# An image kernel on one core: second attention in 9 chunks of 512 queries, exchanges in the scores' PSUM ring, products for two steps at once

**Profiler page.** The page is one execution under the profiler, slowest core; times in us unless marked ns, Lnnn a source line. Parts: engine busy times, 40 slices in busy tenths (PEclk is TensorE's granted clock), DMA queues, the critical chain, the costliest instruction groups (busy, mean ns, idle before and its releaser), DMA issues.

```text
span 451.6 us, 7184 instructions
## 1 busy us (share of the span) xinstructions
PE 385.2 (85%) x2467; PEld 269.8 (60%) x2467; DVE 362.0 (80%) x555; ACT 253.8 (56%) x583; POOL 296.5 (66%) x253
## 2 busy tenths in 40 slices
PE   1897997688888899866769998899999999999996
PEld 1686885577776668766535664455555554555442
DVE  5876239899999989999958766888888888888833
ACT  2365454367656667764435487555565656554672
POOL 4625234999999978999432006667766786668661
PEclk9889898699999999998999989999999999999999
DMA  4000710800001010100000000000000000000000
GB/s 130 0 1 0 110 42 0 121 30 24 23 1 46 2 46 1 47 0 2 1 0 1 0 0 2 0 7 7 0 6 5 6 2 4 7 5 1 6 5 10
DMA packets 3155, 7.94 MB, mean 18 GB/s; under 512 B 752, under 2 KB 1136, under 8 KB 2960
## 3 DMA queue, kind: packets, MB, share of 16 engines
q1 hardware_dynamic: 3120, 7.49, 7.6%
HBM read 1.47 MB, written 0.59 MB: 5 GB/s over the span
## 4 chain that ended last, share of the span: by engine, by line
PE 49%; DVE 32%; issue 11%; ACT 4%; POOL 2%; DMA 1%; SPq 0%; DVEq 0%; ACTq 0%; POOLq 0%
PE ps L689 10%; PE ps L632 9%; DVE yb L1053 9%; PE ps L672 6%; DVE small L1059 4%; PE ps L421 3%; PE ps L532 3%; DVE es L1166 3%; DVE small L1145 3%; DVE rsum L1099 3%; PE ps L557 3%; DVE yb L1086 2%; PE ps L442 2%; PE ps L659 2%; PE ps L650 2%
## 5 line engine op out<-in xcount | busy, mean ns | idle before, releaser
L1145 DVE TENSOR_REDUCE small<-ps 128x1 f32<-128x512 f32 (+1 forms) x180 | 109.5, 633 | 29.1 <-PE ps L632 28.4
L905 ACT ACTIVATE ex<-ps 128x384 f32<-128x384 f32 x216 | 91.4, 495 | 56.6 <-PE ps L672 56.2
L402 POOL TENSOR_TENSOR es<-ex 128x384 f32<-128x384 f32 x58 | 60.2, 1039 | 76.5 <-PE ps L691 44.5
L632 PE MATMUL ps<-kst,qst 96*128 96x512 f32 (+1 forms) x180 | 73.1, 429 | 1.8 <-DVE small L1145 1.3
L364 POOL TENSOR_SCALAR prob<-prob,small 128x576 f32<-128x576 f32 x36 | 55.3, 1536 | 21.4 <-DVE small L1066 21.4
L689 PE MATMUL ps<-ex,vst 128*32 128x384 f32 x432 | 60.9, 497 | 7.8 <-DVE es L1166 7.4
L557 PE MATMUL ps<-yb,gt 120*128 120x120 f32 (+2 forms) x360 | 51.3, 290 | 18.8 <-DVE yb L1086 18.2
L405 POOL TENSOR_TENSOR es<-es,ex 128x384 f32<-128x384 f32 x58 | 60.1, 1037 | 4.5
L557 PEld LDWEIGHTS ps<-yb,gt 120*128 120x128 f32 x360 | 44.4, 194 | 30.9 <-DVE yb L1086 24.8
L383 POOL TENSOR_TENSOR rsum<-rsum,prob 128x576 f32<-128x576 f32 x36 | 57.2, 1591 | 7.2 <-DVE rsum L1099 5.8
L691 PE MATMUL ps<-es,wts 128*32 128x384 f32 x144 | 60.0, 498 | 0.0
(11 more groups left out here) (143 smaller groups left out, 616.5 us busy)
## 6 DMA issues: line engine op xcount, KB each, us to landing
prob<-prob SPq DMA_DIRECT2D x12, 252.0 KB, 2.8
mrest<-mst SPq DMA_DIRECT2D x6, 144.0 KB, 5.7
wts<-in_w SPq DMA_DIRECT2D x1, 857.5 KB, 6.5
mst<-mst SPq DMA_DIRECT2D x4, 192.0 KB, 4.6
x<-in_x SPq DMA_DIRECT2D x2, 288.0 KB, 4.4
out<-res SPq DMA_DIRECT2D x12, 48.0 KB, 1.5
wh<-wl SPq DMA_DIRECT2D x4, 108.0 KB, 3.9
wrst<-wl SPq DMA_DIRECT2D x6, 36.0 KB, 2.2
```

Source lines behind the costliest of these rows:

```text
L402: own(nc.gpsimd.tensor_tensor(v, ex[:, k % EX], ex[:, (k + 1) % EX], ALU.add))
L632: mm(ps[:, k % 2, 0:MAXU[u][1]], qst[b][0:96, q0:q0 + P], kst[b][0:96, MAXU[u][0]:MAXU[u][0] + MAXU[u][1]], start=True, stop=True).then_in ...
L905: A(ex[:, k % EX], ps[:, 3 + k % 4, 0:CH], ACT.Exp).then_inc(S["s_exp"], 1)
L1145: V.reduce_max(mx[:, n % 2, t, u:u + 1], ps[:, k % 2, 0:MAXU[u][1]], AX.X).then_inc(S["a_max"], 1)
```

**Timings so far.**

| what | value |
|---|---|
| time, median of 3 runs | 454.52 us (452.49 to 455.31) |
| time of the profiled execution | 453.39 us |
| its span | 451.6 us |
| mean granted TensorE clock | 0.965 |
| busy in the whole span: PE, DVE, ACT, POOL | 85%, 80%, 56%, 66% |
| busy from 320 to 350 us: PE, DVE, ACT, POOL | 28.64, 25.61, 17.11, 20.94 of 30 us |
| granted clock from 320 to 350 us | 1.00 |
| from the last matmul of x1 to the first scores | 235 to 273 us |

**Task.**

```python
def _L1_conv_ref(x, Wq, bq, Wk, bk, Wv, bv):
    b, c, h, w = x.shape
    n = h * w
    q = _conv1x1(x, Wq, bq).reshape(b, c, n)
    k = _conv1x1(x, Wk, bk).reshape(b, c, n)
    v = _conv1x1(x, Wv, bv).reshape(b, c, n)
    scores = jnp.einsum('bci,bcj->bij', q, k)
    attn = jax.nn.softmax(scores, axis=-1)
    out = jnp.einsum('bcj,bij->bci', v, attn)
    return out.reshape(b, c, h, w)

x = x + _L0_conv_ref(_gn(x), ...)   # contextual attention, deconvolution, convolution
x = x + _L1_conv_ref(_gn(x), Wq, bq, Wk, bk, Wv, bv)
```

**Patch.** The queries of both images are taken as one row of 4608 in 9 chunks of 512 (the fifth has 256 of each image, so its matmuls come in two segments). A unit is now two matmuls of 384 keys into two banks with one VectorE maximum over 768, 12 units a chunk. Units own banks 0 to 3; scores, the row of maxima, the sums to queries and the sums back share a ring of 3 banks (4 to 6), each exchange in a step of its own behind that step's scores. The products with v are issued for two steps at once, and GpSimd makes the sums of all steps but three of the last chunk. `max_parts` has no copies on its way to the rows any more. The projections come in pairs of 384 (12 instead of 24), and the first chunk's maxima are found between them; the normalisation of x1 comes in three parts. The chunk's output is 128 partitions wide and stored by 4 DMAs; x1 is brought to that layout by 12 DMAs.

```diff
+QW = 512
+NQ = B * N // QW
+IT = QW // P
 GROUP = 3
 STEPS = JT // GROUP
-NK = NCH * B * STEPS
-SUM_DVE = 5
-EX = 12
+NK = NQ * STEPS
+EX = 15
+ES = 4
 O_LAG = 2
-UNITS = 15
-
-
-UNITS_AT, UNITS_AHEAD = [2, 2, 3, 3, 2, 3], 5
+
+
+UW = 2 * CH
+UT = N // UW
+UNITS = IT * UT
+UNITS_AHEAD = 4
 PARTS_AT, ROW_AT = 4, 5
 
-COPY_AT, TOQ_AT, BACK_AT = 1, 3, 4
-MAXU = [(0, 512), (512, 512), (1024, 512), (1536, 512), (2048, 256)]
+COPY_AT, TOQ_AT, BACK_AT = 6, 3, 4
 
...
+            for n in (0, NQ // 2, NQ // 2 + 1):
+                for b, q0, c0, w in segments(n):
+                    k = 1 if n == NQ // 2 else NQ // 2
+                    for t in range(w // P):
+                        r = slice(C * (t + c0 // P), C * (t + c0 // P) + C)
+                        src = x1[C * b:C * b + C, q0:q0 + w * k].rearrange("p (n t j) -> p n t j", n=k, j=P)
+                        sp.dma_start(x1q[r, n:n + k], src[:, :, t]).then_inc(S["x1_rows"], 16)
+            for n in range(NQ):
+                sp.wait_ge(S["o_done"], n + 1)
+                for b, q0, c0, w in segments(n):
+                    for t in range(w // P):
+                        r = slice(C * (t + c0 // P), C * (t + c0 // P) + C)
+                        sp.dma_start(out_d[b].rearrange("c h w -> c (h w)")[:, q0 + P * t:q0 + P * t + P],
+                                     res[r, n % 2]).then_inc(S[f"out_done{n % 2}"], 16)
+            sp.wait_ge(S["out_done0"], 16 * IT * ((NQ + 1) // 2))
+            sp.wait_ge(S["out_done1"], 16 * IT * (NQ // 2))
 
...
-                if step >= 2:
-                    pool.wait_ge(S["o_mm"], step - 1)
+                if step >= ES:
+                    pool.wait_ge(S["o_mm"], (step - ES) // 2 + 1)
                 pool.wait_ge(S["s_exp"], k + 2)
-                v = es[:, step % 2]
+                v = es[:, step % ES]
                 own(nc.gpsimd.tensor_tensor(v, ex[:, k % EX], ex[:, (k + 1) % EX], ALU.add))
                 own.wait()
...
             pe.wait_ge(S["x1_ready"], NCH * B)
             pe.wait_ge(S["pv_copied"], NT)
             pe.wait_ge(S["tr_copied"], NT)
             def project(m):
 
-                b, which, c = m // (2 * NCH), m // NCH % 2, m % NCH
-                if m >= 4:
-                    pe.wait_ge(S["proj_done"], m - 3)
-                if m in (0, NCH // 2):
-                    pe.wait_ge(S["g1_low"], 1 + (m > 0))
-                for part in range(2):
-                    last = mm(ps[0:SR, 3 + m % 4, 0:CH], split("wq" if which else "wk", b, part),
-                              gst1[:, CH * c:CH * c + CH], start=(part == 0), stop=(part == 1))
+                b, which, i, bank = PAIRS[m]
+                for h in range(2):
+                    for part in range(2):
+                        c0 = UW * i + CH * h
+                        last = mm(ps[0:SR, bank + h, 0:CH], split("wq" if which else "wk", b, part),
+                                  gst1[:, c0:c0 + CH], start=(part == 0), stop=(part == 1))
                 last.then_inc(S["proj_mm"], 1)
 
...
-            def max_scores(n, i):
-
-                b, c = divmod(n, NCH)
-                t, u = divmod(i, 5)
-                k = 15 * n + i
+            def max_scores(k):
+
+                n, i = divmod(k, UNITS)
+                t, u = divmod(i, UT)
+                b, q0 = queries_of(n, t)
                 if k >= 2:
                     pe.wait_ge(S["a_max"], k - 1)
-                q0 = CH * c + P * t
-                mm(ps[:, k % 2, 0:MAXU[u][1]], qst[b][0:96, q0:q0 + P], kst[b][0:96, MAXU[u][0]:MAXU[u][0] + MAXU[u][1]],
-                   start=True, stop=True).then_inc(S["a_mm"], 1)
+                for h in range(2):
+                    last = mm(ps[:, 2 * (k % 2) + h, 0:CH], qst[b][0:96, q0:q0 + P],
+                              kst[b][0:96, UW * u + CH * h:UW * u + CH * h + CH], start=True, stop=True)
+                last.then_inc(S["a_mm"], 1)
+
+            def bank_free(place):
+
+                if place < 3:
+                    pe.wait_ge(S["proj_low"], SECOND_LOWS - (place < 2))
+                    return
+                kind, i = RING[place - 3]
+                if kind == "scores":
+                    pe.wait_ge(S["s_exp"], i + 1)
+                elif kind == "row":
+                    pe.wait_ge(S["m_row"], i + 1)
+                elif kind == "queries":
+                    pe.wait_ge(S["ot_norm"], i + 1)
+                else:
...
             def scores(n, j):
 
-                b, c = divmod(n, NCH)
                 k = JT * n + j
                 if j == 0:
                     pe.wait_ge(S["m_row"], n + 1)
-                if k == 0:
-                    pe.wait_ge(S["proj_done"], 2 * NCH * B)
-                if k >= 4:
-                    pe.wait_ge(S["s_exp"], k - 3)
-                mm(ps[:, 3 + k % 4, 0:CH], kst[b][:, P * j:P * j + P], qst[b][:, CH * c:CH * c + CH],
-                   start=True, stop=True).then_inc(S["s_mm"], 1)
+                bank_free(RING_AT["scores", k])
+                for b, q0, c0, w in segments(n):
+                    last = mm(ps[:, ring_bank("scores", k), c0:c0 + w], kst[b][:, P * j:P * j + P], qst[b][:, q0:q0 + w],
+                              start=True, stop=True)
+                last.then_inc(S["s_mm"], 1)
 
             def weighted_sums(k):
 
                 n, s = divmod(k, STEPS)
-                pe.wait_ge(S["s_exp"], GROUP * (k + 1))
-                on_dve = sum(sum_on_dve(i) for i in range(k + 1))
-                if sum_on_dve(k):
+                pe.wait_ge(S["s_exp"], GROUP * (k + 2))
+                on_dve = sum(sum_on_dve(i) for i in range(k + 2))
+                if on_dve:
                     pe.wait_ge(S["ex_sum_dve"], on_dve)
-                else:
-                    pe.wait_ge(S["ex_sum"], k + 1 - on_dve)
-                if k == 0:
-                    pe.wait_ge(S["v_copied"], 3)
+                pe.wait_ge(S["ex_sum"], k + 2 - on_dve)
                 if s == 0 and n:
                     pe.wait_ge(S["o_copied"], n)
-                for f in range(GROUP):
-                    mm(ps[32 * f:32 * f + 32, 7, 0:CH], vst[n // NCH][:, GROUP * s + f], ex[:, (GROUP * k + f) % EX],
-                       start=(s == 0), stop=(s == STEPS - 1))
-                mm(ps[96:128, 7, 0:CH], wt("ones")[:, 0:C], es[:, k % 2], start=(s == 0),
-                   stop=(s == STEPS - 1)).then_inc(S["o_mm"], 1)
-
-            for n in range(-1, NCH * B + 1):
+                for h in range(2):
+                    for b, q0, c0, w in segments(n):
+                        for f in range(GROUP):
+                            mm(ps[32 * f:32 * f + 32, 7, c0:c0 + w], vst[b][:, GROUP * (s + h) + f],
+                               ex[:, (GROUP * (k + h) + f) % EX, c0:c0 + w], start=(s + h == 0 and c0 == 0),
+                               stop=(s + h == STEPS - 1), skip_group_check=(c0 > 0))
+                    last = mm(ps[96:128, 7, 0:QW], wt("ones")[:, 0:C], es[:, (k + h) % ES], start=(s + h == 0),
+                              stop=(s + h == STEPS - 1))
+                last.then_inc(S["o_mm"], 1)
...
+            pe.wait_ge(S["g1_low"], 1)
+            project(0)
+            project(1)
+            pe.wait_ge(S["g1_low"], 2)
+            project(2)
+            pe.wait_ge(S["g1_low"], 3)
+            project(3)
+            for k in range(UNITS + UNITS_AHEAD):
+                if k < UT:
+                    pe.wait_ge(S["proj_done"], k + 2)
+                max_scores(k)
+                if k == 0:
+                    pe.wait_ge(S["proj_done"], 3)
+                    project(4)
+                if k == 1:
+                    pe.wait_ge(S["proj_done"], 4)
+                    values(0, 4)
+                    subtract_high(4)
+                if k == 2:
+                    values(4, 8)
+                if k == 3:
+                    values(8, 12)
+                    pe.wait_ge(S["proj_low"], 1)
+                    project(5)
+                if k == 4:
+                    values(12, 16)
+                    subtract_high(5)
+                if k == 5:
...
+                if k == 13:
+                    max_row(0)
...
+            for n in range(NQ + 1):
                 for s in range(STEPS):
-                    units = [divmod(u, UNITS) for u in unit_range(n, s)]
-                    if s == ROW_AT and n + 1 < NCH * B:
-                        max_row(n + 1)
-                    if units:
-                        max_scores(*units[0])
-                    if n < 0:
-                        for m in second_projections(s):
-                            project(m)
-                    if 0 <= n < NCH * B:
+                    units = unit_range(n, s)
+                    for k in units[0:1]:
+                        max_scores(k)
+                    if n < NQ:
                         for f in range(GROUP):
                             scores(n, GROUP * s + f)
-                    for unit in units[1:2]:
-                        max_scores(*unit)
```

(241 more changed lines are left out.)

149 lines of the change are left out of this document (72 added, 77 removed).

**Predicted.** TensorE was taken as the bound, GpSimd close second: first scores near 269 us, eight chunks at 17.6 us (141), then 12, 2 and about 9 us, span 433 to 435, plus 2 to 3 us: 437 us, range 427 to 449.

**Effect.** The edit cost 1.9% of the run time.

The kernel after takes 464.12 us (median of 4 runs, 459.12 to 465.76); beside it the kernel before took 453.5 us (4 runs). The ratio is 1.0189, with a 95% interval of 1.0126 to 1.0251: the kernel became slower by 1.3 to 2.5%, where 437 us was forecast. The profiled execution, at 459.12 us, is the shortest of the four; its span is 457.3 us and its mean granted clock 0.935, against 451.6 us and 0.965 before.

A forecast was written before the change was run, and what follows sets the result against it.

The forecast's parts named there:

- forecast at 433 us: Whole kernel: the span was to end near 433 to 435 us, with the time 2 to 3 us above it.
- instead of 269: End of the opening: first scores were to begin near 269 us, where they began at 273.43 us before.
- 147 us instead of 141: Loop: eight chunks at 17.6 us each were to take 141 us.
- the clock was taken as full: Steady loop: TensorE was said to set the pace, busy for 28.6 of 30 us at full clock.
- forecast about 4 us shorter: Normalisation to first scores: maxima run between ScalarE's projections, which stay about as long in sum, saving about 4 us.
- 17.6 us a chunk: Loop: time taken for a chunk of 512 queries, with TensorE and GpSimd so near each other as bounds.
- 17.0 us against 16.6: Loop: TensorE's work for a chunk of 512, estimated at 16.6 us by counting columns at the pace of the rows.
- about 2.1 us instead of 1: Loop: about 1 us more in waits, from 3 score banks instead of 4 and longer exponentials.
- the second bound: Loop: GpSimd, making the sums of all steps, was to take 17.2 us a chunk for twelve additions and gaps.
- strongest way to a slower kernel: Loop: GpSimd's sums fall behind; 20 us a chunk, nothing gained before it, gives 460 us; slower had chance 0.05 overall.
- not 1.41: GpSimd: an addition of 512 columns should take 1.41 us, judged from 1.042 at 384 and 1.591 at 576.
- 23 us were forecast: Last chunk, without units: 12 us, 2 for last sums, about 9 for products of two steps, exchange and four stores.

**Why the prediction was wrong.**

**The main cause.** The change left TensorE's clock at half for about 27 us between 247 and 285 us and for about 11 us of its last chunk, where the kernel before had it full but for some 3 us. That this clock is enough to turn the outcome is shown by giving TensorE more to do and leaving the order of all work as it is. With the unit matmuls of the opening and the score matmuls of the last chunk issued twice, about 9 us of added matmul work at full clock (32 more matmuls of 384 columns at 0.17 us, 18 of 512 at 0.21 us), the time was 454.34 us, where a kernel that differs from the changed one only in when the products for v are issued took 461.57 us on the same chip. The mean granted clock over the executions was 0.955 against 0.926. Against the kernel before the ratios were 0.9933 with the added work and 1.0189 for the change as made. The opening fell from 42.4 to 38.3 us and the last chunk from 31.7 to 28.6 us.

Three kernels that put one part of the change back also came to within 1% of the kernel before, each with a higher mean clock than 0.926: the exchanges ahead of the scores (458.58 us, clock 0.943), the old opening (454.5 us, 0.932), and products for each step (452.32 us, 0.945). The old opening took the ratio from 1.0100 to 0.9988 at hardly more clock, so the order of the opening counts too; these runs change order and clock together and do not divide the loss between them.

**Where the forecast and the profiled execution part.** The span was forecast at 433 us and was 457.3. Of these 24 us, 11 lie before the first scores (at 280.3 us instead of 269), 6 in the next eight chunks (147 us instead of 141, the first chunk being shorter than the 18.7 us of the others) and 7 in the last chunk. The median execution took 5 us more than the profiled one. The clock at half is enough to account for a kernel slower than before; that the forecast gain of 17 us did not come is also due to the order of the opening and the waits of the loop, as with the added work the kernel was still only 0.7% below the one before.

**The step that failed: the clock was taken as full.** The prediction took the pace of the loop "at full clock" and held it for the opening and the last chunk as well. What TensorE did before its clock fell is in the trace: it waited for VectorE's low parts at 244 to 246 us (0.77 us busy in 2 us), then alternated single units with groups of eight matmuls of 64 columns and waited for ScalarE. In the last chunk no units are left to fill the time between scores, which wait for exponentials, and pairs of products, which wait for two sums. Issuing all products for v in one go did not help (half clock from 249 to 269 us as before, 461.57 us), so their spreading alone is not the cause; which of the opening's pieces would be enough was not separated.

**The opening was forecast about 4 us shorter; it became 8 us longer (34.3 to 42.4 us).** With the unit matmuls issued twice it was 38.3 us, so at least 4 us of it are the clock. These 38.3 us, which hold some 5.4 us of added matmuls, are still 8 more than forecast; how much of the 8 the order costs by itself was not separated. In the chain of waits of that run TensorE and ScalarE take turns: a projection pair (0.95 us), its store (0.90 us), the next pair. The forecast put the maxima between the projections without asking what TensorE's fixed order makes each of them wait for. With the old opening put back in front of the new loop the first scores came after 36.0 us and the time was 454.5 us (ratio 0.9988, 0.9933 to 1.0044).

**The loop: 17.6 us a chunk were forecast, 18.7 came.** The direction was right, as 512 queries cost 19.7 us before. TensorE's own work was sized well: between two equal points of the chain (322.30 to 340.99 us) it is 5.7 us of units, 5.5 of products, 3.8 of scores and 2.0 of exchanges, 17.0 us against 16.6, and 0.5 of the 3.8 are a wait, as three scores take 1.22 us in one step and 0.69 in others. The waits were not: about 2.1 us instead of 1, of which two exponentials of 0.61 us, behind which an exchange gets its bank, are the greater part. They can't simply be moved away: with the exchanges issued ahead of the scores the chunk took 19.4 us.

**GpSimd was taken for the second bound, and its backlog for the strongest way to a slower kernel.** It was neither. A sum of 512 took 1.283 us, not 1.41, and from 300 to 400 us GpSimd waited 15.5 us for exponentials. The time named for that way, 460 us, was near the outcome, but for a reason that did not occur.

**The last chunk: 23 us were forecast from its first scores, about 30 came** (427.4 to 457.3 us). Half clock made one pair of products take 3.6 us instead of 1.8. With the products issued for each step again the last chunk, counted from the store of its row, took 27.0 us instead of 31.7, and the kernel 452.32 us (ratio 0.9934, 0.9889 to 0.9979). So the pairs cost more than they save in this kernel. What they save in the loop is not known: the period of 19.35 us instead of 18.7 without them was read from an execution of 458.62 us, where most took 450.7 to 452.7, and holds a wait of 1.2 us for the copy of the sums, whose place had been chosen for the pairs.

**Falls in the loop.** With the products for v in one go, with matmuls issued twice and with the old opening, two, three and five chunks took 20.3 to 20.4 us instead of 18.7, each with a fall of the clock in the fourth step, where scores wait and the eight narrow matmuls of the sums to queries follow, and with the pair of products behind it at half clock. With that step's scores issued twice as well, every chunk of the profiled execution kept 18.7 us, but with the exchanges ahead of the scores and with products for each step there was no such fall either, and the median (453.21 us) was not clearly below the one without this addition (454.34 us). So what brings the clock down in that step stays open. Such falls may be why three of four executions of the changed kernel took 463.6 to 465.8 us and the profiled one 459.1: their mean granted clocks were 0.918, 0.918 and 0.930 against 0.935, but where the clock fell in them is not known.

What stays open: the changed kernel was timed beside a kernel before of 453.5 us, the variants beside one of 456.5 to 457.5 us. Executions of the kernel before differ with the clock as well: of 23, the shortest (451.68 us) had a mean granted clock of 0.972 and the longest (460.89 us) 0.944. The changed kernel's ratio of 1.0189 and those of the variants are thus less exact than their intervals say; the comparison of 461.57 with 454.34 us on one chip is free of this.

**What to carry to other kernels.**

Read the granted clock of each stage before you price a reordering, and ask of each stretch what TensorE will be doing while it waits: where it is left with waits and a few narrow matmuls, its later work may run at half speed, and work that is repeated for nothing can pay (454.34 against 461.57 us). A larger group of matmuls saves starts, but makes the work before it thinner and the end longer (31.7 against 27.0 us for the last chunk here); price the last iteration by itself. When a part is put back to price it, move what had been tuned to it as well: a copy left in its new place held TensorE up for 1.2 us a chunk here and hid what the part was worth. When exchanges share a ring of banks with the scores, write out for each which read frees its bank, in both orders.

**What the hardware showed that was not expected.**

A sum of two SBUF tiles of 128x512 took 0.68 us on VectorE alone, and 2.3 to 2.4 times as long while GpSimd summed too. From the timelines of VectorE and of GpSimd in the last chunk of the kernel after:

```profile
442.59 1.56 DVE L1138 TENSOR_TENSOR es<-ex 128x512 f32<-128x512 f32 x1
444.18 1.64 DVE L1268 TENSOR_TENSOR es<-es,ex 128x512 f32<-128x512 f32 x1
445.74 0.68 DVE L1138 TENSOR_TENSOR es<-ex 128x512 f32<-128x512 f32 x1
```

```profile
442.32 1.28 POOL L427 TENSOR_TENSOR es<-ex 128x512 f32<-128x512 f32 x1 [5.68 <-ACT ex L990]
443.68 1.59 POOL L430 TENSOR_TENSOR es<-es,ex 128x512 f32<-128x512 f32 x1
```

The first two sums run beside GpSimd's, the third after them. GpSimd's second sum was longer too, 1.59 us where 1.28 is usual. The Trainium skill ("SBUF — State Buffer", section Who interferes with whom) says that a VectorE instruction with two SBUF inputs contends with a GpSimd instruction that reads SBUF; the lines agree, 1.56 and 1.64 against 0.68 us. VectorE's maxima, which read PSUM alone, kept 0.954 us in the loop beside GpSimd.
